# Two unchecked register loads per engine, unit loads paced by TensorE, and an earlier Gelu table in a mixture-of-experts layer

**Profile.** The page is one execution under the profiler, slowest core; times in us unless marked ns, Lnnn a source line. Parts: engine busy times, 40 slices in busy tenths (PEclk is TensorE's granted clock), DMA queues, the critical chain, the costliest instruction groups (busy, mean ns, idle before and its releaser), DMA issues.

```text
span 422.8 us, 9340 instructions
## 1 busy us (share of the span) xinstructions
PE 340.5 (81%) x2585; PEld 275.1 (65%) x2585; DVE 272.4 (64%) x876; ACT 219.8 (52%) x486; POOL 219.6 (52%) x162
## 2 busy tenths in 40 slices
PE   2167976799797969635998899979997999889980
PEld 2166434577475746324887688868886888788860
DVE  5823567327798788987776366747665677656670
ACT  2144886757586755425454255545553555445550
POOL 1032873500067773577788444766535648645632
PEclk9998996679798695566999699999999999999995
DMA  7909932999535441595259875878677778744522
GB/s 150 293 5 325 379 115 120 391 423 361 182 121 178 156 155 55 143 226 199 107 82 182 129 99 93 110 94 106 94 97 90 80 113 109 106 56 49 58 35 25
DMA packets 82324, 62.27 MB, mean 147 GB/s; under 512 B 55792, under 2 KB 75761, under 8 KB 80898
## 3 DMA queue, kind: packets, MB, share of 16 engines
q1 hardware_dynamic: 68516, 43.04, 38.6%
q0 software_dynamic: 13760, 18.63, 25.6%
HBM read 16.15 MB, written 35.27 MB: 122 GB/s over the span
## 4 chain that ended last, share of the span: by engine, by line
PE 62%; DVE 19%; issue 5%; DMA 5%; ACT 4%; SPq 2%; DVEq 1%; POOL 0%; ACTq 0%; POOLq 0%
PE bank L1480 23%; PE bank L1467 22%; DMA reg_a<-inv_rows 2%; DMA con<-consts 2%; PE bank L1322 2%; PE bank L1377 2%; PE bank L1233 2%; DVE reg_z L1110 2%; PE bank L1379 2%; PE bank L1357 1%; PE bank L1333 1%; DVE reg_h L1182 1%; ACT reg_a L609 1%; PE bank L1365 1%; PE bank L1266 1%
## 5 line engine op out<-in xcount | busy, mean ns | idle before, releaser
L536 POOL DMA_INDIRECT out<-reg_h,meta x74 | 117.3, 1585 | 84.8 <-DVE reg_h L1188 39.4
L1467 PE MATMUL bank<-reg_z,w1s 128*128 128x256 f16 x936 | 120.3, 282 | 16.2 <-issue 15.0
L1467 PEld LDWEIGHTS bank<-reg_z,w1s 128*128 x936 | 93.9, 101 | 31.6 <-issue 18.1
L1480 PE MATMUL bank<-w2s,reg_h 128*128 x888 | 111.2, 276 | 3.9 <-DVE reg_h L1182 3.8
L515 POOL DMA_INDIRECT slot_rows<-reg_z,slots x64 | 66.1, 1033 | 61.6 <-DVE slots L1038 39.4
L1480 PEld LDWEIGHTS bank<-w2s,reg_h 128*128 128x128 f16 x888 | 87.3, 99 | 16.1 <-issue 4.9
L709 ACT ACTIVATE reg_a<-bank,b1s 128x256 f32<-128x256 f32 x156 | 73.3, 473 | 39.8 <-PE bank L1467 35.2
L721 ACT ACTIVATE reg_h<-bank,meta 128x256 f32<-128x256 f32 x74 | 35.0, 473 | 71.1 <-PE bank L1480 62.8
L1182 DVE SCALAR_TENSOR_TENSOR reg_h<-reg_a,reg_h 128x256 f16<-128x256 f32 x156 | 66.6, 427 | 5.4
L1188 DVE SCALAR_TENSOR_TENSOR reg_h<-reg_w,meta,reg_h 128x256 f32<-128x256 f32 x74 | 35.8, 484 | 47.3 <-ACT reg_h L721 46.9
L1180 DVE TENSOR_SCALAR reg_h<-reg_a 128x256 f16<-128x256 f32 x156 | 47.7, 306 | 23.4 <-ACT reg_a L709 16.3
(11 more groups left out here) (200 smaller groups left out, 403.0 us busy)
## 6 DMA issues: line engine op xcount, KB each, us to landing
slot_rows<-reg_z SPq DMA_DIRECT2D x8, 1360.0 KB, 10.6
reg_h<-w SPq DMA_DIRECT2D x12, 512.0 KB, 8.9
out<-reg_p SPq DMA_DIRECT2D x8, 512.0 KB, 3.7
reg_w<-w SPq DMA_DIRECT2D x4, 512.0 KB, 10.8
reg_a<-inv_rows SPq DMA_DIRECT2D x8, 193.5 KB
out<-reg_z SPq DMA_DIRECT2D x1, 1280.0 KB, 17.4
out<-reg_h,meta POOLq DMA_INDIRECT x74
reg_a<-masks SPq DMA_DIRECT2D x1, 1056.0 KB, 13.0
```

Source lines behind the costliest of these rows:

```text
L536: nc.gpsimd.indirect_dma_start(out=out.rearrange("t p c -> (t p) c"), out_offset=bass.IndirectOffsetOnAxis(ap=meta[:, p, s, 0:1], axis=0), ...
L1467: last = mm(bank[(0, 2, 3)[n % 3]][:, 0:UNIT], w1s[:, wp, bass.ds(expert[p], 1), kt, j * P:(j + 1) * P].rearrange("p e c -> p (e c)"), xT[ ...
L1480: last = mm(bank[4 + n % 4][:, 0:H], hT[:, p % 2, hp, f, s * P:(s + 1) * P], w2s[:, wp, bass.ds(expert[p], 1), f, :].rearrange("p e c -> p ...
```

**Timings so far.**

| what | value |
| --- | --- |
| time, median of 3 | 424.14 us |
| profiled execution | 424.62 us, its span 422.8 us |
| busy: PE, DVE, ACT, POOL | 340.5, 272.4, 219.8, 219.6 us |
| chain that ended last: PE, DVE, issue | 62%, 19%, 5% of the span |
| granted TensorE clock, mean | 0.889 |
| granted TensorE clock, slice by slice (40 of 10.57 us, in tenths) | 9998996679798695566999699999999999999995 |
| layer stage: 12 matmuls in the steady part of the chain | 1.31 us |

**Computes.**

```python
logits = xf @ router_w + router_b
probs = softmax(logits)
topk_p, topk_i = top_k(probs, 2)                 # 4096 tokens, 8192 rows in all
topk_p = topk_p / clip(topk_p.sum(-1), 1e-9)
...                                              # rank of each row within its expert, capacity 1280
buf = zeros.at[slot].set(xf[token])              # rows sorted by expert
h = gelu(buf @ w1[e] + b1[e])                    # 256 -> 512, exact gelu
eo = h @ w2[e] + b2[e]                           # 512 -> 256
out = out.at[token].add(eo * weight)
```

**Modification.**

- The unit numbers are read at units 0 and 7 alone, seven and then 32 values, without range checks, on all four engines. TensorE reads the first seven during the last attention group.
- SyncE starts the load of unit p when TensorE has finished layer 1 of unit p - 3 (units 3 to 6) or p - 5 (units 7 and later). Before, units 0 to 6 were loaded as the attention's last groups went on, and later ones when their buffer came free (p - 8). The last residual is sent behind the load of unit 3.
- A Gelu of one column is put behind the last exponentials.

```diff
-        def unit_values(engine, column, p, low, high):
-            turn, count = (0, EARLY) if p < EARLY else (1, min(8, POS - p))
+        def unit_values(engine, column, turn):
+            first, last = ((0, EARLY), (EARLY, POS))[turn]
             values = nc.values_load_multi_w_load_instructions(
-                table[0:1, turn, column, p:p + count], engines=[engine], min_val=low, max_val=high)[1]
-            return {p + n: value for n, value in enumerate(values)}
-        def new_values(p):
-            return p == 0 or (p >= EARLY and (p - EARLY) % 8 == 0)
+                table[0:1, turn, column, first:last], engines=[engine],
+                skip_runtime_bounds_check_because="the table holds places of a sort of NU units and constants")[1]
+            return {first + n: value for n, value in enumerate(values)}
...
-            def load_units(first, last):
-                sp.wait_ge(table_ready, 1 if last <= EARLY else 2)
-                for p in range(first, last):
-                    if new_values(p):
-                        rows = unit_values(mybir.EngineType.SP, 0, p, 0, UNIT * (NU - 1))
-                    if p < XB:
-                        sp.wait_ge(o_done, TPG * (p + 1))
-                    else:
-                        sp.wait_ge(l1_done, FT * (p - XB + 1))
+            def load_unit(p, ahead):
+                if p < XB:
+                    sp.wait_ge(o_done, TPG * (p + 1))
+                wait(sp, l1_done, FT * (p - ahead + 1))
...
-                    load_units(0, EARLY)
+                    sp.wait_ge(table_ready, 1)
+                    rows.update(unit_values(mybir.EngineType.SP, 0, 0))
+                    for p in range(3):
+                        load_unit(p, 3)
+                if g == NG - 1:
+                    load_unit(3, 3)
                 send_residual(g)
+            for p in range(4, EARLY):
+                load_unit(p, 3)
             for c in range(EARLY_CHUNKS, len(CHUNKS)):
                 sp.wait_ge(sent_low[c], 16 * len(chunk_tiles(c)))
                 sp.wait_ge(sent_high[c], 16 * len(chunk_tiles(c)))
-            load_units(EARLY, POS)
+            sp.wait_ge(table_ready, 2)
+            rows.update(unit_values(mybir.EngineType.SP, 0, 1))
+            for p in range(EARLY, POS):
+                load_unit(p, AHEAD)      # AHEAD = 5
...
             route_exps(last)
+            nc.scalar.activation(warm[:, 0:1], epsr[:, :], ACT.Gelu)
             rows_high(last, chunk_tiles(last)[1:2])
...
                 residual(g, range(TPG - 1))
+                if not more:
+                    pe.wait_ge(table_ready, 1)
+                    expert.update(unit_values(mybir.EngineType.PE, 1, 0))
...
             for p in range(POS):
-                if new_values(p):
-                    pe.wait_ge(table_ready, 1 if p < EARLY else 2)
-                    expert.update(unit_values(mybir.EngineType.PE, 1, p, 0, E - 1))
+                if p == EARLY:
+                    pe.wait_ge(table_ready, 2)
+                    expert.update(unit_values(mybir.EngineType.PE, 1, 1))
```

More of the change, by code:

```diff
@@ L61 @@
 RY = 8
+AHEAD = 5
 FT = FF // P
@@ L432, in send_residual @@
                              hout[:, g % 2, :, :]).then_inc(hout_sent[g % 2], 16)
-            def load_units(first, last):
-                sp.wait_ge(table_ready, 1 if last <= EARLY else 2)
-                for p in range(first, last):
-                    if new_values(p):
-                        rows = unit_values(mybir.EngineType.SP, 0, p, 0, UNIT * (NU - 1))
-                    if p < XB:
-                        sp.wait_ge(o_done, TPG * (p + 1))
-                    else:
-                        sp.wait_ge(l1_done, FT * (p - XB + 1))
[L444 to L450, removed]
+            def load_unit(p, ahead):
+                if p < XB:
+                    sp.wait_ge(o_done, TPG * (p + 1))
+                wait(sp, l1_done, FT * (p - ahead + 1))
+                b = p % XB
+                sp.dma_start_transpose(out=xT[b], in_=slot_x[bass.ds(rows[p], UNIT), 0:2 * H]
+                                       ).then_inc(landed[b], 16)
+                wait(sp, meta_landed[b], 16 * (p // XB))
+                sp.dma_start(meta[:, p, :, :],
+                             slot_rows.bitcast(I32)[bass.ds(rows[p], UNIT), H:H + META].rearrange(
+                                 "(s p) c -> p s c", p=P)).then_inc(meta_landed[b], 16)
+            rows = {}
             def fill(first):
@@ L726, in _ @@
             for p in range(POS):
-                if new_values(p):
+                if p in (0, EARLY):
                     act.wait_ge(table_ready, 1 if p < EARLY else 2)
-                    expert.update(unit_values(mybir.EngineType.Activation, 1, p, 0, E - 1))
+                    expert.update(unit_values(mybir.EngineType.Activation, 1, 0 if p < EARLY else 1))
                 for j in range(FT):
@@ L1194, in _ @@
             for p in range(POS):
-                if new_values(p):
+                if p in (0, EARLY):
                     dve.wait_ge(table_ready, 1 if p < EARLY else 2)
-                    expert.update(unit_values(mybir.EngineType.DVE, 1, p, 0, E - 1))
+                    expert.update(unit_values(mybir.EngineType.DVE, 1, 0 if p < EARLY else 1))
                 for j in range(FT):
@@ L1399, in rank @@
                    base_b[0:1, :].unsqueeze(1).to_broadcast([1, n, E]), start=False, stop=True).then_inc(ranks_done, 1)
+            expert = {}
             def count_early():
@@ L1486, in _ @@
             pe.wait_ge(hc_ready, NT)
-            expert = {}
             for p in range(POS):
-                if new_values(p):
-                    pe.wait_ge(table_ready, 1 if p < EARLY else 2)
-                    expert.update(unit_values(mybir.EngineType.PE, 1, p, 0, E - 1))
+                if p == EARLY:
+                    pe.wait_ge(table_ready, 2)
+                    expert.update(unit_values(mybir.EngineType.PE, 1, 1))
                 for j in range(FT):
```

**Predicted.** The prediction took TensorE's matmul chain from 231 us on, interrupted by register reads, to set the end. Savings of 7.8 + 0.9 + 2.3 = 11.0 us gave 413.1 us; 0.6 us for the clock made 412.5 us (407.5 to 416.5).

**Outcome.** New time over old: 1.214, so slower.

The change made the kernel slower by a fifth: 515.07 us, median of ten runs (512.61 to 517.48), against 424.1 us (422.62 to 425.8). The ratio is 1.214, with an interval of 1.210 to 1.218. The profiled execution took 512.95 us, its span is 511.2 us.

What follows compares the result with a forecast made beforehand.

Steps and rivals of the forecast that it cites:

- the first one: From 231 us on TensorE sets the end: the chain is almost only its matmuls, interrupted by register reads.
- "the checks": At the unit 7 read, taken for most of its 2.95 us cost; ScalarE's first read loses them too.
- paced loads that come late: Loads in the layers: 0.4 us wait at some 32 units returns 12.8 us, 425.3 us; slower by over 0.2% 0.03.
- The three late reads: TensorE's last three reads in the chain: removed whole, 2.42 + 2.62 + 2.75 = 7.8 us saved.
- VectorE's wait ahead of its first split: At the first read: 3.48 us holds VectorE's read; about 1.2 us left for it, 2.3 us less.
- The 4.2 us of TensorE's own first read: TensorE's first read: doesn't come back whole, since TensorE then waits for VectorE's routing of the last chunk.
- The read at unit 7: TensorE's chain: 32 unchecked values in place of 8, 2 us where 2.95 stood, 0.9 us less.
- The clock, on which the prediction had put 0.6 us: Behind the unit 7 read: twelve matmuls took 2.74 us against 1.31; a shorter gap may spare part, 0.6 us.
- the 11 us (7.8 + 0.9 + 2.3): Sum of gains: three late reads 7.8, read at unit 7 0.9, first read 2.3; gives 413.1 us before the clock.

**Why the prediction was wrong.**

The prediction was 412.5 us (407.5 to 416.5), faster with a chance of 0.94; 515.07 us was measured.

**The main cause: a range check at each matmul.** The change left the range out of the read together with its check. In its trace the checks then stand at the uses of the values: on TensorE 39 became 1,824, one for each matmul of the layers, in the sequence of its matmuls. With the range stated and the check still left out, the trace has no check on TensorE, at the read or at a use. With TensorE's checks alone put into the kernel before, it took 518.64 us against 425.31 us; with the ranges stated in the changed kernel and nothing else changed, it took 419.79 us. In the steady part a unit took 7.96 us in place of 5.24 us: 2.72 us more, which over the 35 units of two tiles would make 95 us. The measured difference, 515.07 - 419.79, is 95.3 us; that it fits so closely is luck, since the estimate takes all 35 units as steady and leaves out the four units of one tile.

**The step that failed** is the first one: that the steady chain of matmuls (1.31 us for twelve) stays as it was, so that only what interrupts them can change. It rose to between 1.40 and 2.22 us. The prediction priced "the checks" as something that is paid once for each value when it is read, and took "without checks" at its word. It never asked what the check had been giving to the uses. No row of the profile before shows that; the diff does, where the two arguments for the range go out. The way to a slower kernel that the prediction named, paced loads that come late, didn't happen either: the profile after shows no wait of TensorE for a load, and undoing the pacing with ranges stated gave 418.73 us against 419.79 us, within the spread.

**How a check costs so much.** In layer 2, twelve matmuls with a check each took 1.40 us in the second tile of a unit, and 2.03 to 2.08 us in the first tile, which has eight address operations besides. So an address operation costs about (2.05 - 1.40) / 8 = 0.08 us of the stream. If a check costs the same, some 0.04 us is left for a matmul, and layer 1 before, with eight address operations for twelve matmuls, needs 12 x 0.04 + 8 x 0.08 = 1.1 us. These are estimates from those rows. 1.1 is under the 1.31 us that the steady chain took before, so the array set the pace; with twelve checks more it is 2.1 us, and the stream does.

The starts of TensorE's instructions in the trace of the kernel after give the same picture (medians, start to start):

| from | to | us |
| --- | --- | --- |
| check | address operation right behind it | 0.077 |
| check | next check, one matmul between | 0.097 |
| address operation of layer 1 | next check, one matmul between | 0.124 |
| address operation of layer 2 | next check, one matmul between | 0.112 |

By these, twelve matmuls with their checks and eight address operations make 8 x (0.077 + 0.124) + 4 x 0.097 = 2.0 us in layer 1, where 2.11 to 2.22 us was measured, and 8 x (0.077 + 0.112) + 4 x 0.097 = 1.9 us in the first tile of layer 2, where it was 2.03 us; the second tile makes 12 x 0.097 = 1.2 us, where it was 1.40 us.

With checks left in layer 2 alone the kernel took 437.94 us, and layer 1 took 1.32 us again. By the prices of the estimate the 48 matmuls, 24 address operations and 24 checks of a unit of that kernel make 48 x 0.04 + 48 x 0.08 = 5.8 us; four of its units (300.34 to 323.66) took 23.32 us, 5.83 us each. That trace also shows the stream ahead of the array: a stretch that by the estimate is faster than the array (layer 1) let the next, slower one start ahead, by the 0.42 us from 301.25 to 301.67 us in the example above, and that one took 1.31 us for twelve matmuls with a check each. The granted clock was 0.99 in the slow layers, so the clock has no part in it. The record of a check is 0.018 us of its 0.077; what the rest is, no run shows.

**What was right.** The three late reads went away. They had cost 2.42 + 2.62 + 2.75 = 7.8 us. VectorE's wait ahead of its first split fell from 3.48 to 1.44 us, where about 1.2 us was expected: behind a read of 1.57 us stood seven checks of some 0.28 us each, and these went. The first of these in the chain of waits of the kernel before (start us, us, what; DVEq is VectorE's sequencer, line 360 the read):

```profile
189.31 1.57 DVEq L360
...
191.23 0.19 DVEq L360
...
191.51 0.18 DVEq L360
```

The 4.2 us of TensorE's own first read didn't come back whole, as was said: its wait for VectorE's routing grew from 3.4 to 6.2 us.

**What was mis-sized.** The read at unit 7 was to cost 2 us with 32 unchecked values, where 2.95 us stood with eight checked ones. It cost 8.19 us after, and 7.04 us with the ranges stated. VectorE reads seven values in 1.50 us, so each costs about 0.21 us, and 32 of them 6.9 us by estimate; the record of its read of 32 is 7.54 us after. On TensorE the records are 7.97 us for 32 values after, 8.88 us with the ranges stated, and 2.49 us for eight before, behind which the eight checks took 2.24 us. So the checks were about half of that work, and not most of it. Nor did all of the work show as a wait: before, TensorE's stream came to the read at 228.93 us, 2.1 us ahead of the end of the matmuls (231.04), and with the ranges stated at 229.47 us, again 2.1 us ahead (231.58). (On VectorE the checks were the larger part: seven took 2.0 us beside a read of 1.57 us.) Four unchecked reads of eight cost TensorE 2.34, 2.60, 2.48 and 2.56 us, 10.0 us in all, in the kernel before with its checks moved to the matmuls; one read of 32 costs 8.19 us in the same slow stream. So most of what merging took away at units 15, 23 and 31 came back at unit 7. The clock, on which the prediction had put 0.6 us, gave nothing back either: behind this wait twelve matmuls took 2.74 us, as before.

With that, the sum of the change with its ranges stated is: 7.8 us from the late reads, 7.04 - 2.95 = 4.1 us given back at unit 7, and 1.8 us at the first unit (from the end of the routing operation ahead of VectorE's read to the first matmul of layer 2: 9.09 us before, 7.27 us then). That makes 5.5 us. Measured were 425.31 - 419.79 = 5.5 us, or 6.8 us without the slowest of four runs: about half of the 11 us (7.8 + 0.9 + 2.3) that the prediction had summed for the same three places. The match to a tenth is luck. The two profiled executions that these rows come from differ by 3.5 us in span (422.8 and 419.3 us), and the one with ranges stated ended that routing operation 1.6 us later, at 191.1 us in place of 189.4; the profiled execution of the changed kernel ended it at 185.9 us. So the stages ahead of the layers differ among these three executions by as much as the gain.

**What to carry to other kernels.**

In this kernel a range check that was dropped where a value is read came back at each place where it is used: TensorE's 39 checks became 1,824, and 424.1 us became 515.07. Stating the range and leaving out the check had neither (419.79 us). So compare the number of instructions of each engine before and after: here 2,118 more stood on the page's first line. The small matmuls of the layers, twelve in 1.31 us, kept that pace with eight address operations among them; with twelve checks besides they took 2.03 to 2.22 us. A busy TensorE at a granted clock of 0.99, with weight loads busy for 58% of the time in place of 84%, pointed to the stream of instructions. Several reads of values merged into one saved little, since the time went by the values on TensorE: 2.49 us for eight, 7.97 us for 32. Such a read is better placed where its engine has other work, as TensorE's first read was here: its 1.26 us from 170.30 us of the span lie beside matmuls of the attention, and no wait is put to it. For the read at unit 7 that was not tried.

**What the runs showed of the hardware.**

- The matmuls of the two layers left a limited time for other instructions of TensorE's stream: two address operations for three matmuls cost nothing (1.31 us for twelve, as without them in the second tile of layer 2), one check for each was already at the limit (1.40 us, and 1.31 us where the stream had run ahead), and both together took 2.03 to 2.22 us.
- Reading values from a table into registers took, by the records of the kernel after, 1.26 us for seven and 7.97 us for 32 on TensorE, and 1.50 and 7.54 us on VectorE: 0.18 to 0.25 us each. With the ranges stated TensorE's read of 32 took 8.88 us, and its wait there was 7.04 us.
- The clock behind a wait of TensorE fell by the same amount whether the wait was 2.95 us or 7.04 us. In both, after matmuls without a break at a granted clock of 1.00, it was 0.50 in the stretches of 4.5 and 4.9 us shown here, and 1.00 again soon after (246 to 251 us, and 242 to 247 us in the kernel before). Behind the shorter waits of the kernel before (2.42, 2.62 and 2.75 us) it was 1.00, and twelve matmuls took 1.48 us in place of 2.74; the last row below is behind the first of them. In the kernel with TensorE's checks alone it was 1.00 behind a wait of 2.60 us, but 0.50 shortly after those of 2.34, 2.48 and 2.56 us (246.7 to 249.9, 379.8 to 383.0 and 444.6 to 447.9 us). So these runs don't show that a read at unit 7 as short as was predicted would have kept the clock. The windows of the kernel with ranges stated (stretch and its length, busy time and instructions of PE, its weight loads, DVE, ACT and POOL, then the granted clock, the DMA share and GB/s):

```profile
226.00:231.00 5.00, 5.00 (x49) 4.48 (x47) 3.78 (x9) 2.84 (x6) 4.08 (x4) 1.00 1.05 138
238.60:243.50 4.90, 4.88 (x24) 3.46 (x25) 1.44 (x4) 0.95 (x2) 3.11 (x2) 0.50 0.38 39
246.00:251.00 5.00, 5.00 (x49) 4.48 (x47) 3.41 (x10) 2.60 (x7) 3.29 (x2) 1.00 0.61 88
```

And those of the kernel before, around its read at unit 7 and behind its read at unit 15:

```profile
226.00:231.00 5.00, 5.00 (x47) 4.26 (x44) 3.49 (x10) 2.78 (x6) 4.08 (x4) 1.00 1.19 205
234.00:238.50 4.50, 4.50 (x22) 3.19 (x23) 1.57 (x4) 0.95 (x2) 1.55 (x1) 0.50 1.00 172
281.00:286.00 5.00, 4.58 (x42) 4.10 (x43) 1.67 (x6) 2.13 (x5) 3.85 (x3) 1.00 0.65 79
```
